# Moving the softmax-shift transpose ahead of two weighing steps, and the first group's loads behind the last V store

**Profile.** How to read it: one execution, slowest core, us unless ns; L and a number is a source line. 1 busy time by engine, 2 the same in 40 slices (tenths; PEclk the granted TensorE clock), 3 DMA queues, 4 the chain that set the end, 5 groups by cost and what they waited for, 6 DMA issues and landing times.

```text
span 997.8 us, 17229 instructions
## 1 busy us (share of the span) xinstructions
PE 976.0 (98%) x6315; PEld 802.3 (80%) x6315; DVE 716.9 (72%) x1967; ACT 383.7 (38%) x661; POOL 473.1 (47%) x477
## 2 busy tenths in 40 slices
PE   5999999999999999999999999999999999999997
PEld 5888898897886666666666679999999999999996
DVE  6877495775558999989999776666666666666655
ACT  6321120210137777777778662222222222222221
POOL 1455563644449999999998811111111111111110
PEclk9999999999999999999999999999999999999999
DMA  9653635348248887666665462222223332222101
GB/s 350 227 183 114 212 135 185 124 145 209 91 147 211 201 213 184 173 159 144 156 148 148 135 208 86 88 85 85 85 85 85 85 85 85 84 77 77 59 22 43
DMA packets 80852, 135.11 MB, mean 135 GB/s; under 512 B 8040, under 2 KB 47232, under 8 KB 77696
## 3 DMA queue, kind: packets, MB, share of 16 engines
q1 hardware_dynamic: 80768, 134.00, 45.5%
HBM read 93.07 MB, written 40.38 MB: 134 GB/s over the span
## 4 chain that ended last, share of the span: by engine, by line
PE 88%; DVE 5%; DMA 3%; issue 1%; POOL 1%; ACT 1%; SPq 1%; POOLq 0%; DVEq 0%
PE bank L1462 20%; PE bank L1464 20%; PE bank L1463 20%; PE bank L1566 7%; PE bank L1544 7%; PE bank L1582 7%; DMA q_t<-shift_l 2%; PE bank L1603 1%; PE bank L1742 1%; PE bank L1609 1%; DVE ln_st L1046 1%; PE bank L1552 1%; DVE xt_raw L1157 1%; DMA k_t<-k_scratch 1%; DVE turn L1096 1%
## 5 line engine op out<-in xcount | busy, mean ns | idle before, releaser
L1119 DVE CUSTOM_DVE_ANT_0 bank<-bank,row_mask 128x384 f32<-128x384 f32 (+3 forms) x512 | 234.6, 519 | 36.7 <-PE bank L1544 36.5
L714 POOL TENSOR_TENSOR ln_rs<-ln_ve,minus_half 128x1 f32<-128x1 f32 x52 | 53.1, 1021 | 346.4 <-DVE ln_mm L1055 346.4
L920 ACT ACTIVATE prob<-bank 128x512 f32<-128x512 f32 x320 | 173.6, 599 | 27.3 <-PE bank L1566 18.4
L1464 PE MATMUL bank<-wf_l,xt_h 128*128 128x384 f32 (+3 forms) x384 | 130.1, 339 | 0.0
L1462 PE MATMUL bank<-wf_h,xt_h 128*128 128x384 f32 (+3 forms) x384 | 129.8, 338 | 0.3 <-DVE z L1311 0.3
L1463 PE MATMUL bank<-wf_h,xt_l 128*128 128x384 f32 (+3 forms) x384 | 129.7, 338 | 0.0
L1462 PE MATMUL bank<-xt_h,wq_h 128*128 128x512 f32 x304 | 119.0, 391 | 0.0
L1544 PE MATMUL bank<-k_t,q_t 96*128 96x384 f32 (+3 forms) x512 | 118.0, 328 | 0.9 <-DMA k_t<-k_scratch 0.9
L1463 PE MATMUL bank<-xt_h,wq_l 128*128 128x512 f32 x304 | 118.5, 390 | 0.0
L1464 PE MATMUL bank<-xt_l,wq_h 128*128 128x512 f32 x304 | 118.4, 389 | 0.0
L783 POOL TENSOR_TENSOR key_sum<-key_sum,prob 128x512 f32<-128x512 f32 x92 | 116.6, 1292 | 0.0
(11 more groups left out here) (128 smaller groups left out, 1948.9 us busy)
## 6 DMA issues: line engine op xcount, KB each, us to landing
q_t<-q_scratch SPq DMA_DIRECT2D x32, 512.0 KB, 5.3
q_scratch<-turn_h SPq DMA_DIRECT2D x16, 512.0 KB, 2.8
q_scratch<-turn SPq DMA_DIRECT2D x16, 512.0 KB, 3.2
q_t<-q_scratch SPq DMA_DIRECT2D x32, 256.0 KB, 5.5
att_scratch<-att SPq DMA_DIRECT2D x32, 256.0 KB, 2.9
at_raw<-att_scratch SPq DMA_DIRECT2D x16, 512.0 KB, 4.1
x<-x SPq DMA_DIRECT2D x16, 512.0 KB, 4.2
out<-z SPq DMA_DIRECT2D x15, 512.0 KB, 2.9
```

Of the source, the lines that this page charges most:

```text
L714: nc.gpsimd.tensor_tensor(ln_rs[j][:], ln_ve[j][:], minus_half[:], ALU.pow).then_inc(count, 1)
L920: nc.scalar.activation(prob[n % 2][:, i, :, :].rearrange("p h q -> p (h q)"), score_bank(n, i)[:], ACT.Exp, scale=INV_SQRT_HD).then_inc(pr ...
L1119: last = nc.vector.tensor_tensor_reduce(out=row, in0=row, in1=row_mask[:, SEQ - w:SEQ], scale=1.0, scalar=LOWEST, op0=ALU.add, op1=ALU.max ...
L1464: return mm(dst, a_h, w_l, start=False, stop=stop, skip_group_check=True)
```

**Old kernel.**

| what | value |
|---|---|
| time, median of 3 runs | 999.08 us (995.83 to 999.77) |
| profiled execution | 999.77 us, span 997.8 us |
| PE (TensorE matmul) busy | 976.0 us, 98% |
| DVE (VectorE) busy | 716.9 us, 72% |
| POOL (GpSimd) busy | 473.1 us, 47% |
| ACT (ScalarE) busy | 383.7 us, 38% |
| chain that ended last | PE 88%, DVE 5%, DMA 3% |

**Task.**

```python
def attention(x):                      # x normalised
    q, k, v = split(x @ w_qkv.T + b_qkv)        # 32, 8 and 8 heads of 32
    q, k = rope(q), rope(k)
    k, v = repeat(k, 4), repeat(v, 4)
    s = where(causal, q @ k.T / sqrt(32), -1e20)
    return (softmax(s) @ v) @ w_o.T + b_o

def ffn(x):                            # x normalised
    weights, selected = top_k(x @ gate_w.T, 2)
    w = one_hot(selected) * softmax(weights)
    return x @ base_w.T + base_b + 2.0 * lora(x, lora_A, lora_B, w)

x = x + layernorm(attention(layernorm(x)))
x = x + layernorm(ffn(layernorm(x)))
```

**Patch.** In the list that orders TensorE's work for groups 0 to 29, T moves from behind V3 to between V1 and V2 (it is no longer next to R2). In SyncE's program the row mask and the loads of group 0 move from ahead of the store of the last V tile of batch 2 to behind it, next to the loads of groups 1 to 3; the wait for the projections of batch 2 moves with them.

```diff
--- before.py
+++ after.py
@@ -63,7 +63,7 @@
 LN = 3
 
 
-ORDER = ("S0 R0 R1 S1 S2 V0 V1 V2 V3 T R2 R3 R4 "
+ORDER = ("S0 R0 R1 S1 S2 V0 V1 T V2 V3 R2 R3 R4 "
          "S3 S4 S5 R5 D S6 R6 R7 S7 R8 S8 S9 R9 R10").split()
 ORDER_OUT = [("S0 S1 S2 V0 V1 V2 V3 S3 S4 S5 T D S6 S7 O0 S8 O1 S9 O2 "
               "O3 O4 O5 O6 O7").split(),
@@ -553,7 +553,9 @@
             for b in range(BATCH):
                 for p in range(PAIRS):
                     if b == BATCH - 1 and p == 0:
-                        for n in range(1, SLOTS):
+                        sp.wait_ge(proj_ps, 2 * USES * (BATCH - 1))
+                        sp.dma_start(row_mask[:], row_mask_h).then_inc(mask_loaded, 16)
+                        for n in range(SLOTS):
                             load_group(n)
                     store_pair(b, p)
                     after, t = b + 1, TT * (b + 2)
@@ -571,10 +573,6 @@
                 for t in range(TT * b, TT * b + TT):
                     if t == NT - 2:
                         load_shift(1)
-                    if t == NT - TT - 1:
-                        sp.wait_ge(proj_ps, 2 * USES * (BATCH - 1))
-                        sp.dma_start(row_mask[:], row_mask_h).then_inc(mask_loaded, 16)
-                        load_group(0)
                     store_v(t)
                 if b + 2 < BATCH:
                     load_x(TT * (b + 2) + 2)
```

**Effect.** Change in run time: +1.1%.

The changed kernel takes 1008.65 us in the median of 4 runs (1007.29 to 1009.93), the kernel before 998.1 us in 4 runs. The ratio is 1.0107, with a 95% interval of 1.0095 to 1.0119: slower by 10.7 us of 998, outside the range that I gave.

What follows compares the result with a forecast made beforehand. The prediction took TensorE, busy 98% of the span, to bound the kernel. Plus 1.6 us for later first loads and minus 1.7 us for earlier shift rows came near zero: 999.0 us, range 996.0 to 1001.8 us.

Steps and rivals of the forecast that it cites:

- The sum of the prediction: Over the whole kernel: plus 1.6 us for first loads, minus 1.7 us for shift rows, near zero, so 999.0 us.
- the strongest way to the slower side: In the weighing block: breaking it costs TensorE a 0.2 us bubble in each of 29 groups, about 1006 us; chance 0.06.
- Later first loads: First attention group: loads start about 1.6 us later, TensorE's wait grows from 0.9 to about 2.5 us, plus 1.6 us.
- The shift rows earlier: Shift for the next group: transpose about 0.7 us earlier, transfers only about 0.3 us earlier, gaining 1.5 to 2 us.
- the 4.1 us of the forecast: Attention groups: excess over the 8.81 us pitch, summed over 27 steps, nearly all in six; the most to be gained.
- No new wait for the maxima: Transpose's new place: its maximum was there some 0.8 us ahead in the group looked at, so no new wait expected.

**Why the prediction was wrong.**

**The main cause.** I had taken the transpose for a piece of 0.2 us that can stand anywhere on TensorE. It can't. In these runs TensorE's products fall into two kinds: the weighing and the denominators, which have 32 stationary columns, and the scores, the row scores and the projection, which have 128. Time is added where one kind follows the other. The transpose behaves like the second kind, and it was put into the middle of weighing products, which adds two such changes to each group. From the first weighing product (V0) to the end of the row scores behind the block (R2 to R4) a group took 3.09 us before and 3.42 us after, and the groups moved from 8.81 to 9.13 us apart. With the transpose moved and the loads left in their place the kernel took 1005.24 us against 997.66 us (ratio 1.0069, 95% interval 1.0051 to 1.0086). That is some two thirds of the loss of 10.7 us. With the transpose only one weighing step earlier, between V2 and V3, the 3.42 us were the same. With a redundant wait taken away from the row scores they were the same too. With the transpose done as an ordinary float32 product with the identity they fell to 3.28 us in the new place, and were 3.27 us in the old one.

A row of the old trace that I hadn't looked at shows the same price from the other side. During the last projection the transpose stands between full-width products, and the chain of waits of the kernel before has it at 0.11 us:

```profile
256.97 0.23 PE bank L1464
257.19 0.11 PE bank L1552
257.30 0.23 PE bank L1462
```

Behind weighing products it took 0.21 us, so that change costs 0.10 us. Between the transpose and the row scores nothing is added: R2 to R4 took 0.59 us behind it, and 0.25 + 0.17 + 0.18 = 0.60 us where they stand between full-width products of the projection:

```profile
259.38 0.25 PE bank L1544 x2
...
261.69 0.17 PE bank L1544
...
263.92 0.18 PE bank L1544
```

The price of the other way shows in every group of the kernel before too. The first score behind the denominators, which are 32-column products, takes 0.43 us in the chain, and its like further on 0.23:

```profile
437.27 0.43 PE bank L1566
...
438.12 0.23 PE bank L1566
```

So from V0 to R4 the old order paid one change, 0.10 us. The new order pays three: the same 0.10 us into the transpose, 0.14 us back into the weighing products, 0.19 us into the row scores. The Trainium skill, page TensorEngine Tiling (Array Packing), section Key Properties, says that changing the tiling mode drains TensorE, and changing just the tile does not. By that page the prices are drains. The traces agree in where time is added, with 0.10, 0.14 and 0.19 us, and in that none was added where the ordinary float32 product stood inside the block (0.20 us there and behind the block); no row shows a drain itself.

What makes the two kinds stays open. Every 32-column product of this kernel is also an ordinary float32 product, which the profile lists as two instructions, and every product of the other kind is a float32r product or a transpose, listed as one. So the width and the number format change at the same places, and no run separates them. Nor does one say why the change costs 0.10 us ahead of the transpose and 0.19 ahead of the row scores.

**The term that failed.** The sum of the prediction had no term for the cut. It stood only as the strongest way to the slower side: a bubble of 0.2 us in each of 29 groups, about 1006 us, under a chance of 0.06. The sum put at nothing what measured 0.32 us in each group, 9.3 us in 29 groups. The rival named the right place, and its size was read too low, since it counted one bubble where the diff makes two new changes of kind. The prediction had also seen the 0.20 us of idle before the transpose's weight load and not asked what it was the price of.

**Later first loads.** I forecast that the wait for the first keys would grow from 0.9 to about 2.5 us and cost 1.6 us. The wait was 2.4 us, so this step held, though the same wait varied between 0.4 and 1.4 us in six kernels with the loads in their old place. What was missing is the clock: after the longer wait the granted clock fell (0.66 on average over 4 us, so it was at the lower of its two levels, 1.2 GHz, for part of it), and the next products took 0.43 us each instead of 0.23. That is 1.6 us more, so 3.1 us in all. With the loads moved alone the wait was 2.9 us, the clock 0.68, and the kernel 2.7 us slower (ratio 1.0027, 1.0004 to 1.0051).

**The shift rows earlier.** I forecast a gain of 1.5 to 2 us from shift rows whose transfers start 0.3 us earlier. The cast of VectorE came 0.4 us earlier after the block's start, and over 27 groups the waits beyond the undisturbed distance fell by 2.4 us (from 241.43 - 27 x 8.81 = 3.6 to 247.66 - 27 x 9.13 = 1.2; the 4.1 us of the forecast were counted from one group earlier). About 2.0 us of it lie in groups that stood for the transfers of shift rows, and 0.5 in two groups of the kernel before that were late by 0.27 and 0.28 us without such a wait. This step held in sign and roughly in size, but not all of it is the earlier start: groups that are 0.32 us longer also give the transfers more time, and no run separates the two.

**No new wait for the maxima.** This held nearly: between 300 and 560 us the transpose's weight load waited for a maximum twice, 1.2 us in total, against once, 0.2 us, before, and none of it is on the list of waits of the products themselves. The row scores' weight load is listed with 4.2 us in 21 such waits, but with the wait taken away from the program (and the transpose moved alone) the kernel took 1005.50 us against 1005.24, and the same idle time was listed as issue, 5.6 us in 28 times. So those are the change of kind under another name.

**The sum.** 6.9 us for the order alone and 2.7 us for the loads alone make 9.6 us by the ratios (7.6 and 3.5, 11.1 us, by the medians); the whole change measured 10.7 us, within the intervals. The single profiled executions differ by only 8.0 us (1007.73 and 999.77), partly because the one after reached the wait for the first keys 1.7 us sooner (224.3 against 226.0 us), after a stretch in which no instruction differs. Two kernels with the loads in their old place reached it at 224.3 and 224.4 us as well, so this is no effect of the change.

**What to carry to other kernels.**

On a TensorE that never waits, what counts of a small instruction is not its length but its neighbours: look up which products have few stationary columns and which the full width, and which format they have; count the changes between the kinds in a period of the loop, and price each from the chain of waits (here 0.1 to 0.2 us, times 29 groups). Moving an instruction for an earlier result is worth it if the wait that it removes is larger than the changes it adds; here 2.4 us of waits were saved at a price of 8.6 us. When a wait before TensorE is lengthened, look for the clock behind it as well as for the wait.

**What the runs showed that I had not expected.**

- The float32 transpose has 16 stationary columns, as the profile shows, and behaves like a full-width product: 0.59 us for the row scores R2 to R4 right behind it. An ordinary float32 product with the same operands behaves like the 32-column kind: 0.78 us for the same row scores.
- That ordinary product, also with 16 columns, costs 0.20 us behind the weighing block; put inside the block it shows as 0.09 us, with the other 0.11 us in the weighing products behind it (0.76 us where 2.29 - 1.64 = 0.65 was the whole block's share). The time of a piece in the chain isn't always its price; what the pieces around it take has to be added up too.
- A single wait of 2.4 us behind a long dense stretch was enough for the low clock, and its cost was as large as the added wait. Six kernels with 0.4 to 1.4 us at the same place kept the full clock.
